# Expert stage: hi and lo parts finished in the expert's own turn, side work spread, logits in 32 columns

### What does this kernel compute?

```python
# x: 8192 tokens x 256;  E, H, K = 16, 128, 8
logits = _l2norm(xf) @ _l2norm(gate_w).T
scores = jax.nn.sigmoid(logits)
topk_scores, topk_idx = jax.lax.top_k(scores, K)
topk_w = topk_scores / jnp.sum(topk_scores, axis=-1, keepdims=True)
combine = jnp.sum(jax.nn.one_hot(topk_idx, E, dtype=xf.dtype) * topk_w[..., None], axis=1)
g = jnp.einsum('nd,edh->neh', xf, w_gate)
u = jnp.einsum('nd,edh->neh', xf, w_up)
y = jnp.einsum('neh,ehd->ned', jax.nn.silu(g) * u, w_down)
routed = jnp.einsum('ned,ne->nd', y, combine)
shared = jax.nn.silu(xf @ sw_gate) * (xf @ sw_up) @ sw_down
return (routed + shared).reshape(b, l, d)
```

### Which lines change?

The expert stage alone is changed. `h_hi` and `h_lo` of an expert are made at the end of its own turn, behind that turn's side work. The side work is placed in other turns, some of it in halves: transposes and their splits in turns next to each other, logits in turn 7 on TensorE, routing steps in turns 11 to 13, the transpose of the combine weights before the down product of turn 12 and its copy in turn 14. The hi and lo parts of the router's weights lie side by side in `gT_both`, so a matmul of xT_hi writes 32 columns (its products with hi and with lo); ScalarE copies the small half out of PSUM and VectorE adds it before the scaling. There are 4 matmuls of logits for each 128 tokens instead of 6.

```diff
--- before.py
+++ after.py
@@ -808,7 +808,9 @@
         gate_unit = sb("gate_unit", [EXPERTS, D])
         gate_sq = sb("gate_sq", [EXPERTS, D])
         gate_n = sb("gate_n", [EXPERTS, 4])
-        gT = [sb("gT_hi", [128, KD, EXPERTS], F32R), sb("gT_lo", [128, KD, EXPERTS], F32R)]
+        gT_both = sb("gT_both", [128, KD, 2 * EXPERTS], F32R)
+        gT = [gT_both[:, :, 0:EXPERTS], gT_both[:, :, EXPERTS:2 * EXPERTS]]
+        lg_small = sb("lg_small", [128, GC, EXPERTS])
         x_in = sb("f_x_in", [128, GC, D])
         x_res = sb("f_x_res", [128, GC, D])
         x_sq = sb("x_sq", [128, D])
@@ -842,7 +844,7 @@
 
         names = """f_const_loaded w_hi_ready w_split gate_ready gate_chain gate_sq_ready gT_ready gT_hi gT_read
             f_x_loaded f_x_normed ln_chain f_mean_ready xT_ready xT_hi_ready xT_read sq_ready norm_chain
-            lg_ready lg_read tanh_ready route_chain cbT_ready cbT_read comb_stored
+            lg_ready lg_small_read lg_summed lg_read tanh_ready route_chain cbT_ready cbT_read comb_stored
             gu_ready silu_done gated_done h_done h_hi_done h_ready down_done y_stored y_chain y_mean_ready
             y_normed f_res_loaded out_ready out_stored""".split()
         S = {n: sem(n) for n in names}
@@ -852,6 +854,9 @@
 
         block = ctx.enter_context(nc.Block())
         INTERLEAVE = 4
+
+        def lg4(part):
+            return job_bank[:, 0:GC * 2 * EXPERTS].rearrange("p (c w e) -> p c w e", c=GC, w=2)[:, :, part, :]
 
         LN = GC + 12
         ROUTE = 1 + 2 * GC + 4
@@ -917,6 +922,7 @@
                     if e == 9 and not last:
 
                         wait_apart(sp, S["xT_ready"], KD * (g + 2), passed["sp"])
+                        wait_apart(sp, S["sq_ready"], GC * (g + 2), passed["sp"])
                         if isinstance(g, int):
                             if g + 2 < GROUPS:
                                 load_x(g + 2)
@@ -960,11 +966,15 @@
                 pe.wait_ge(S["xT_read"], KD * (g + 1))
                 if isinstance(g, int) and g == 0:
                     pe.wait_ge(S["gT_read"], KD)
-                steps = [(k, a, b) for k in range(KD) for a, b in PARTS]
                 for c in range(GC):
-                    for t, (k, a, b) in enumerate(steps):
-                        last = mm(job_bank[:, c * EXPERTS:(c + 1) * EXPERTS], xT[par][a][:, k, c * CH:(c + 1) * CH],
-                                  gT[b][:, k, :], start=(t == 0), stop=(t == len(steps) - 1))
+                    at = c * 2 * EXPERTS
+                    mm(job_bank[:, at:at + 2 * EXPERTS], xT[par][0][:, 0, c * CH:(c + 1) * CH],
+                       gT_both[:, 0, :], start=True, stop=False, skip_group_check=True)
+                    for k in range(KD):
+                        mm(job_bank[:, at:at + EXPERTS], xT[par][1][:, k, c * CH:(c + 1) * CH],
+                           gT[0][:, k, :], start=False, stop=False, skip_group_check=True)
+                    last = mm(job_bank[:, at:at + 2 * EXPERTS], xT[par][0][:, 1, c * CH:(c + 1) * CH],
+                              gT_both[:, 1, :], start=False, stop=True, skip_group_check=True)
                 last.then_inc(S["lg_ready"], 1)
 
             def cbt(g):
@@ -1028,13 +1038,13 @@
                         gu(g, par, e + 2, first)
                     elif not last:
                         gu(g + 1, 1 - par, e + 2 - ALL_E, False)
-                    if not last and e in (4, 6):
-                        xt(g + 1, 1 - par, (e - 4) // 2)
-                    if not last and e == 8:
+                    if not last and e in (4, 5):
+                        xt(g + 1, 1 - par, e - 4)
+                    if not last and e == 7:
                         lg(g + 1, 1 - par)
+                    if not last and e == 12:
+                        cbt(g + 1)
                     down(g, par, e)
-                    if not last and e == 13:
-                        cbt(g + 1)
 
             for g in range(GROUPS):
                 group(g, g % 2, g == 0, g == GROUPS - 1)
@@ -1062,6 +1072,12 @@
                 if not (isinstance(n, int) and n == 0):
                     act.wait_ge(S["sq_ready"], n)
                 a_(x_sq[:, :], x_in[:, c, :], ACT.Square, accum_out=n2[:, c:c + 1]).then_inc(S["sq_ready"], 1)
+
+            def small_logits(g):
+                act.wait_ge(S["lg_ready"], g + 1)
+                if g > 0:
+                    act.wait_ge(S["lg_summed"], g)
+                a_(lg_small[:, :, :], lg4(1), ACT.Copy).then_inc(S["lg_small_read"], 1)
 
             def tanh(g):
                 act.wait_ge(S["lg_read"], g + 1)
@@ -1105,15 +1121,12 @@
                 xt_hi(0, 0, k)
             for e in range(INTERLEAVE):
                 split_hi(e)
+            small_logits(0)
             tanh(0)
 
             def group(g, par, first, last):
                 for e in range(ALL_E):
                     silu(g, par, e)
-                    if e > 0:
-                        h_hi(g, par, e - 1)
-                    elif not first:
-                        h_hi(g - 1, 1 - par, ALL_E - 1)
                     if e == 1 and not first:
                         store_y(g - 1)
                     if first and e + INTERLEAVE < ALL_E:
@@ -1122,14 +1135,16 @@
                         if e in (5, 6):
                             squares(g + 1, 2 * (e - 5))
                             squares(g + 1, 2 * (e - 5) + 1)
-                        if e in (7, 9):
-                            xt_hi(g + 1, 1 - par, (e - 7) // 2)
-                        if e == 12:
+                        if e in (6, 7):
+                            xt_hi(g + 1, 1 - par, e - 6)
+                        if e == 9:
+                            small_logits(g + 1)
+                        if e == 11:
                             tanh(g + 1)
+                    h_hi(g, par, e)
 
             for g in range(GROUPS):
                 group(g, g % 2, g == 0, g == GROUPS - 1)
-            h_hi(GROUPS - 1, 1, ALL_E - 1)
             store_y(GROUPS - 1)
 
 
@@ -1160,13 +1175,13 @@
                     ins = v.scalar_tensor_tensor(dst, tmp, 1.5, dst, ALU.add, ALU.mult)
                 ins.then_inc(chain, 1)
 
-            def ln_stats(g, first_group):
+            def ln_stats(g, first_group, chunks):
                 dve.wait_ge(S["f_x_loaded"], 16 * (g + 1))
                 if not first_group:
                     dve.wait_ge(S["f_x_normed"], GC * g)
-                for c in range(GC):
+                for c in chunks:
                     v.bn_stats(stats[:, c, :], x_in[:, c, :]).then_inc(S["ln_chain"], 1)
-                for c in range(GC):
+                for c in chunks:
                     wait_apart(dve, S["ln_chain"], LN * g + c + 1, passed["dve"])
                     v.bn_aggr(mv[:, c, :], stats[:, c, :]).then_inc(S["f_mean_ready"], 1)
 
@@ -1190,13 +1205,17 @@
                 v.tensor_tensor(xT[par][1][:, k, :], job_bank[:, :], xT[par][0][:, k, :].bitcast(F32),
                                 ALU.subtract).then_inc(S["xT_read"], 1)
 
+            def sum_logits(g):
+                dve.wait_ge(S["lg_small_read"], g + 1)
+                if g > 0:
+                    dve.wait_ge(S["tanh_ready"], g)
+                v.tensor_tensor(logits[:, :, :], lg4(0), lg_small[:, :, :], ALU.add).then_inc(S["lg_summed"], 1)
+
             def scale_logits(g):
-                dve.wait_ge(S["lg_ready"], g + 1)
                 dve.wait_ge(S["norm_chain"], 12 * (g + 1))
-                if not (isinstance(g, int) and g == 0):
-                    dve.wait_ge(S["tanh_ready"], g)
-                v.tensor_tensor(logits[:, :, :], job_bank[:, 0:GC * EXPERTS].rearrange("p (c e) -> p c e", c=GC),
-                                rnorm[:, :, :].to_broadcast([128, GC, EXPERTS]), ALU.mult).then_inc(S["lg_read"], 1)
+                dve.wait_ge(S["lg_summed"], g + 1)
+                v.tensor_tensor(logits[:, :, :], logits[:, :, :], rnorm[:, :, :].to_broadcast([128, GC, EXPERTS]),
+                                ALU.mult).then_inc(S["lg_read"], 1)
 
             def route_step(g, n):
 
@@ -1255,11 +1274,11 @@
                 v.tensor_tensor(h[i][1][:, :], h32[i][:, :], h[i][0][:, :].bitcast(F32),
                                 ALU.subtract).then_inc(S["h_ready"], 1)
 
-            def y_stats(g):
+            def y_stats(g, chunks):
                 dve.wait_ge(S["y_stored"], 2 * (g + 1))
-                for c in range(GC):
+                for c in chunks:
                     v.bn_stats(stats_y[:, c, :], y[:, c, :]).then_inc(S["y_chain"], 1)
-                for c in range(GC):
+                for c in chunks:
                     wait_apart(dve, S["y_chain"], LN * g + c + 1, passed["dve"])
                     v.bn_aggr(mv_y[:, c, :], stats_y[:, c, :]).then_inc(S["y_mean_ready"], 1)
 
@@ -1270,7 +1289,7 @@
                            S["y_chain"], LN * g + GC)
 
 
-            ln_stats(0, True)
+            ln_stats(0, True, range(GC))
             for n in range(12):
```

(47 more changed lines are left out.)

### What does the profiler show before the change?

The page is one execution under the profiler, slowest core; times in us unless marked ns, Lnnn a source line. Parts: engine busy times, 40 slices in busy tenths (PEclk is TensorE's granted clock), DMA queues, the critical chain, the costliest instruction groups (busy, mean ns, idle before and its releaser), DMA issues. The chain is left out here.

```text
span 3016.9 us, 47722 instructions
## 1 busy us (share of the span) xinstructions
PE 2835.0 (94%) x17026; PEld 1740.9 (58%) x17026; DVE 2276.0 (75%) x4772; ACT 1611.9 (53%) x3079; POOL 541.9 (18%) x664
## 2 busy tenths in 40 slices
PE   5999999999999999999998389999999999999997
PEld 3434443444434434444333278888888888888886
DVE  5899999999999999999994266666665666666654
ACT  1577777777777777777777133223232232222232
POOL 4010310311303103121011311111111111111112
PEclk8899999999999999999999589999999999999999
DMA  5212343133223330333210142222222222222221
GB/s 94 38 24 42 44 78 49 31 57 44 57 41 60 51 51 29 57 44 63 39 28 15 47 142 78 75 78 74 76 69 64 75 78 78 77 75 75 75 70 53
DMA packets 120397, 180.59 MB, mean 60 GB/s; under 512 B 14161, under 2 KB 76769, under 8 KB 118113
## 3 DMA queue, kind: packets, MB, share of 16 engines
q1 hardware_dynamic: 120160, 177.55, 27.2%
HBM read 108.81 MB, written 17.30 MB: 42 GB/s over the span
## 5 line engine op out<-in xcount | busy, mean ns | idle before, releaser
L578 DVE TENSOR_REDUCE score_max<-sm_bank 128x1 f32<-128x512 f32 x2048 | 1306.4, 683 | 116.0 <-PE sm_bank L314 107.1
L511 ACT ACTIVATE probs<-st_bank 128x512 f32<-128x512 f32 x2048 | 1097.7, 599 | 348.4 <-PE st_bank L302 346.6
L314 PE MATMUL sm_bank<-qk_stack 64*128 64x512 f32 x2048 | 794.5, 463 | 21.6 <-DMA qk_stack<-qk_stack 10.7
L302 PE MATMUL st_bank<-qk_stack 64*128 64x512 f32 x2048 | 749.2, 450 | 21.6 <-ACT probs L511 20.6
L314 PEld LDWEIGHTS sm_bank<-qk_stack 64*128 64x128 f32 x2048 | 328.0, 188 | 575.2 <-DVE score_max L578 528.8
L1078 ACT ACTIVATE gate_act<-g_bank 128x512 f32<-128x512 f32 x272 | 162.4, 597 | 833.6 <-PE u_bank L990 833.6
L324 PE MATMUL o_bank<-probs,v_quad 128*32 128x512 f32 x4096 | 546.1, 605 | 8.5 <-ACT o_sb L501 7.3
L1244 DVE TENSOR_TENSOR gated<-gate_act,u_bank 128x512 f32<-128x512 f32 x256 | 176.1, 688 | 341.4 <-ACT gate_act L1078 341.0
L302 PEld LDWEIGHTS st_bank<-qk_stack 64*128 64x128 f32 x2048 | 308.8, 185 | 72.0 <-ACT probs L511 49.1
L1004 PE MATMUL y_bank<-f_w_hi,h_hi 128*128 128x256 f32 x1088 | 316.7, 291 | 34.9 <-DVE h_lo L1255 34.9
L1004 PE MATMUL y_bank<-f_w_hi,h_lo 128*128 128x256 f32 x1088 | 308.3, 283 | 0.0
(11 more groups left out here) (184 smaller groups left out, 3557.6 us busy)
## 6 DMA issues: line engine op xcount, KB each, us to landing
cb<-comb_dram SPq DMA_DIRECT2D x256, 256.0 KB, 3.8
qk_stack<-qk_parts SPq DMA_DIRECT2D x384, 128.0 KB
x_in<-in_x SPq DMA_DIRECT2D x8, 1024.0 KB, 6.1
x_res<-in_x SPq DMA_DIRECT2D x16, 512.0 KB, 3.8
x<-x_res SPq DMA_DIRECT2D x16, 512.0 KB, 2.9
f_x_in<-x SPq DMA_DIRECT2D x16, 512.0 KB, 3.9
f_x_res<-x SPq DMA_DIRECT2D x16, 512.0 KB, 7.0
out<-f_x_res SPq DMA_DIRECT2D x16, 512.0 KB, 4.6
```

Source lines behind the costliest of these rows:

```text
L302: mm(st_bank[tile % RING][:, :], k_stack[q][p][rows, kc * CH:(kc + 1) * CH], q_stack[q][p][rows, f * HALF:(f + 1) * HALF], start=True, sto ...
L314: mm(sm_bank[n % RING][:, :], q_stack[q][p][rows, tok:tok + CH], k_stack[q][p][rows, half * HALF:(half + 1) * HALF], start=True, stop=True ...
L511: nc.scalar.activation(probs[kc % 2][:, j, :], st_bank[(4 * U + j) % RING][:, :], ACT.Exp).then_inc(exp_done, 1)
L578: v.reduce_max(score_max[f][:, HC * (2 * p + e) + c, half:half + 1], sm_bank[n % RING][:, :], AX_X).then_inc(smax_read, 1)
```

### How long did it take before?

| | |
|---|---|
| median of 3 runs | 3024.37 us (3019.69 to 3027.46) |
| the profiled execution | 3018.67 us, span 3016.9 us |
| busy TensorE, VectorE, ScalarE, GpSimd | 94%, 75%, 53%, 18% |
| mean granted TensorE clock | 0.971 |
| down products waiting for h_lo | 34.9 us |
| matmuls of gate and up: 6 groups | 215.0 to 218.4 us each |
| matmuls of down: 3 groups | 307.2 to 316.7 us each |

### What was expected?

The prediction took TensorE to bound the expert stage. Breaks 25, logits 14 and clock 4 us, less 1 us of new waits, made 42 us: 3024.4 - 42 = 2982 us, range 2966 to 3000.

### Did it help?

Change in run time: -2.1%.

The changed kernel takes 2959.52 us (median of 8 runs, 2958.52 to 2961.03), the kernel before 3024.17 us (median of 8, 3019.69 to 3029.44). The ratio is 0.9787, 95% interval 0.9776 to 0.9797: 65 us faster, and by the interval at least 61. The profiled execution after took 2960.43 us, its span is 2958.6 us.

What follows compares the result with a forecast made beforehand.

Steps and rivals of the forecast that it cites:

- the breaks: TensorE's waits for h_lo in the expert stage, nearly all once per token group: 25 of 26.5 us would go.
- the clock: Granted clock of 0.95 and 0.77 around the logits matmuls: fewer breaks and narrow matmuls may give back about 4 us.
- TensorE sets the time: Expert stage: TensorE is busy nearly without a break, so only fewer or faster instructions or fewer breaks shorten it.
- the own turn and the earlier combine weights: Group boundary: h_lo in its own turn and weights about 8 us earlier both take away TensorE's 1.29 us wait.
- The new waits: Transposed weights with about 1 us of room after routing, and side work ahead of h_lo: 1 us lost in all.
- the slow case: Side work ahead of h_lo costs TensorE 3 us more than saved in 15 groups: about 3040 us; slower given 0.04.
- The logits: Router matmuls in the expert stage: 16 instead of 24 per group save 0.9 us, 14 us over 16 groups.

### Why was the prediction right in direction and too small?

The main cause of the outcome is the order of work on VectorE and ScalarE. Before, the hi and lo parts of an expert's h were made in the next expert's turn, behind that expert's products, and TensorE stood idle twice in each group of tokens: 1.2 to 1.8 us at the group's boundary and 0.27 us in turn 7. With the hi and lo parts moved into their own turn and nothing else changed, the kernel went from 3026.7 to 2976.5 us, and TensorE had no wait left in the stage's middle. The second cause is the shorter block of logits, 16 matmuls instead of 24. Own turn and 32-column logits together, without the rest of the change, measured 2959.47 us; the whole change measures 2959.52 us.

The forecast was 2982 us, 42 us less, and the range began at 2966 us; the kernel took 65 us less. The waits and their causes were named rightly. The step that failed is the sizing of two terms: the breaks were put at 25 us and were 31.4, the clock was put at 4 us and was 9.5 in the profiled execution. Point by point:

- That TensorE sets the time and its breaks are the price: right. In 1150 us of the stage's middle it was idle 25 us before and 0.3 us after.
- That the own turn and the earlier combine weights would each take the wait at the boundary away: right. Each was put alone into the kernel before; the own turn left no wait of TensorE in the stage's middle (2976.5 us), the earlier weights only the small one of turn 7 (2996.41 us). Beside the own turn and the shorter logits, the earlier weights added nothing. The new waits that I charged 1 us for did not come. Nor did the slow case of 3 us more per group. By its own terms, 45 us more less the 14 us of the logits, that case would have given about 3055 us and not the 3040 us that I wrote.
- The breaks, sized at 25 us: too small. The idle rows say 26.5 us, and I dropped 1.5 us of that. I also took nearly all of it for the wait at the boundary; that is 22.6 us of it, and the other 4.0 us are the short waits of turn 7. By the starts of the blocks around it, a break cost 0.16 us more than its idle row says (1.46 us against 1.29 us at a boundary, 0.43 against 0.27 in turn 7). The row counts from the end of the last matmul, which is recorded with 0.39 us, while in the stream the next one starts 0.23 us after its start; the difference is the 0.16 us. The thirty breaks in the trace come to 25.0 us at the boundaries and 6.4 us in turn 7: 31.4 us, all gone.
- The logits, 14 us: right. The block went from 2.60 to 1.70 us; 16 groups make 14.4 us. With the first block, which runs at a lower clock at the stage's start, and two blocks into which a fall reached, it is 15.5 us.
- The clock, sized at 4 us: the term that was furthest off for its size. I read one fall in one group and spoke of some groups, without counting them. The trace of before holds six, and they stretch the blocks of gate, up and down products by 9.5 us in all. One follows a break at a boundary; five follow the 24 matmuls of logits. After, there is none. I had named both causes, breaks and narrow matmuls, but not that each brings the clock down without the other, so that both had to go. With short logits but the breaks left in, it fell five times, each time at a break of a boundary. With all breaks gone and the 24 matmuls left in one block, it fell three times (in the kernel before) and four times (in the changed one), each time behind the logits. With only the boundary breaks gone, eight times, behind the logits too. With both gone, never.

The three terms and about 2 us of small differences elsewhere in the stage, 31.4 + 9.5 + 15.5 + 2, are the 58.3 us between the profiled executions. The medians are 64.7 us apart, as the profiled execution of before, at 3018.67 us, lies 5.5 us under the median of its kernel, and that of after 0.9 us over. I priced the terms by a fast execution and took them off the median. Those last 6 us are in no trace, but each execution's mean granted clock is on record. Fourteen further executions of the kernel before took 3020.18 to 3035.22 us. Those up to 3022.3 us had 0.970 or 0.971, those of 3024.8 to 3031.4 us 0.968 to 0.970, and the slowest 0.966. From 0.971 to 0.966 is 0.005 of 3020 us, by estimate 15 us, as much as those executions lie apart. Executions of one kernel with equal times differ by up to 0.002, so the slowest executions of before did spend more time at the lower clock, and for the median one it is likely. Where in the kernel this time lies, and whether longer breaks have a part in it, is not shown.

### What carries over to other kernels?

When one engine sets the time, look at what stands ahead of its next operand in the order of the helping engines, before making anything faster: here one late transfer of about 3 us per group was harmless or cost 25 us per run, by whether the part that TensorE needed next stood behind it. Size a break from start to start of the work around it, not by its idle row. And count the stretches under full clock over the whole stage before pricing them. Here they followed breaks and also unbroken runs of narrow matmuls. Where such a run can't be made shorter, try it in two turns: that took all four falls out of the trace here.

### What did the runs show of the hardware?

The clock fell while TensorE had no idle time at all. In the kernel before, 24 matmuls of 16 columns ran without a break from 1950.88 to 1953.57 us, and behind them the down product ran at 1.2 instead of 2.4 GHz. Timeline of the kernel before; at full clock these matmuls start 0.12 us apart:

```profile
1953.57 0.56 PE L1004 MATMUL y_bank<-f_w_hi,h_hi 128*128 128x256 f32 x1
1953.93 0.42 PE L1004 MATMUL y_bank<-f_w_hi,h_lo 128*128 128x256 f32 x1
1954.15 0.42 PE L1004 MATMUL y_bank<-f_w_lo,h_hi 128*128 128x256 f32 x1
```

With 24 such matmuls it happened in some groups and not in others of the same kernel: in 5, 3, 8 and 4 of the 15 blocks behind the stage's start, in the four kernels that have them in one block. Behind 12 of them in a row, or the block of 16 matmuls, it happened in none of the four traces that have such blocks. Each fall, wherever it came, stretched the work around it by about 1.6 us.

Behind a break of 1.79 us the same is seen, 0.8 us after the work has begun again. Timeline of the kernel before, at a group's boundary, 0.12 us apart at first and 0.21 us from 2069.48 us on:

```profile
2068.64 0.39 PE L1004 MATMUL y_bank<-f_w_hi,h_hi 128*128 128x256 f32 x1 [1.79 <-DVE h_lo L1255]
2068.87 0.28 PE L1004 MATMUL y_bank<-f_w_hi,h_lo 128*128 128x256 f32 x1
2068.99 0.28 PE L1004 MATMUL y_bank<-f_w_lo,h_hi 128*128 128x256 f32 x1
...
2069.48 0.42 PE L1004 MATMUL y_bank<-f_w_hi,h_hi 128*128 128x256 f32 x1
2069.69 0.42 PE L1004 MATMUL y_bank<-f_w_hi,h_lo 128*128 128x256 f32 x1
```

This break was the longest of that trace, and behind the other fourteen at the boundaries, of 1.22 to 1.72 us, the clock did not fall. With the short logits alone it fell at breaks of 1.81, 1.90, 1.93, 2.70 and 2.92 us, and not at one of 1.98 us nor at those of up to 1.76 us.

The Trainium skill, page "TensorE: Matmul & The Clock Gate", section "Part 1: The HAM clock gate", ties the lower clock to TensorE being idle; its section "A second HAM failure mode: psum-queue depth-cycling" adds that short idle times between groups of matmuls can make the clock swing. The falls at boundary breaks of 1.79 to 2.92 us agree with the second in kind. The falls behind the logits, with no idle time between the matmuls, do not fit an explanation by idle time, and there the measurement decides.

A matmul of 32 columns started 0.11 us after the one before, as one of 16 did, and one of 256 columns 0.12 us after; the traces have one weight load for each. Up to 256 columns the number of matmuls was the price here, not their width; one of 512 columns started 0.23 us after the one before.
